# Reordering the start-up, the steady order and the last period of a fused layer's first part

**Trace summary.** How to read it: one execution, slowest core, us unless ns; L and a number is a source line. 1 busy time by engine, 2 the same in 40 slices (tenths; PEclk the granted TensorE clock), 3 DMA queues, 4 the chain that set the end, 5 groups by cost and what they waited for, 6 DMA issues and landing times. The chain is left out here.

```text
span 1060.0 us, 19336 instructions
## 1 busy us (share of the span) xinstructions
PE 945.3 (89%) x5800; PEld 840.6 (79%) x5800; DVE 793.9 (75%) x2393; ACT 590.9 (56%) x1175; POOL 544.2 (51%) x652
## 2 busy tenths in 40 slices
PE   2279999999999999875989999999998999973998
PEld 2269999999999999874568888888887888863787
DVE  2647777777777777663368999999997899972676
ACT  2036666666666666552546666777665677621342
POOL 2126666666666665453424555545544455432564
PEclk9589999999999999897989999999999999965899
DMA  3201311111111114002299999999999999982310
GB/s 128 80 21 31 41 41 40 40 40 42 45 45 42 42 42 160 16 16 76 29 123 145 155 155 153 155 154 154 155 145 135 150 156 148 139 104 91 120 60 21
DMA packets 134814, 96.32 MB, mean 91 GB/s; under 512 B 11208, under 2 KB 129104, under 8 KB 134096
## 3 DMA queue, kind: packets, MB, share of 16 engines
q1 hardware_dynamic: 133200, 91.20, 56.5%
q0 software_dynamic: 1536, 4.20, 1.4%
HBM read 31.92 MB, written 13.11 MB: 42 GB/s over the span
## 5 line engine op out<-in xcount | busy, mean ns | idle before, releaser
L300 POOL TENSOR_TENSOR gelu_lo<-gelu_out,gelu_hi 128x384 fp32r<-128x384 f32 x128 | 152.0, 1213 | 34.4 <-DVE gelu_hi L492 32.4
L898 POOL TENSOR_TENSOR B_decayed_u<-B_scan_in 128x512 f32<-128x512 f32 x48 | 62.1, 1294 | 89.6 <-DMA B_scan_in<-B_stage 77.9
L615 PE MATMUL psA<-x2T_hi,ternary_up 128*128 128x384 f32 x256 | 94.1, 368 | 10.6 <-DVE residual L595 10.4
L662 PE MATMUL psA<-ternary_down,gelu_hi 128*128 128x256 f32 x384 | 98.3, 293 | 5.0 <-POOL gelu_lo L300 4.1
L662 PE MATMUL psA<-ternary_down,gelu_lo 128*128 128x256 f32 x384 | 94.6, 284 | 0.0
L615 PE MATMUL psA<-x2T_lo,ternary_up 128*128 128x384 f32 x256 | 87.7, 343 | 0.0
L886 POOL TENSOR_TENSOR B_y<-B_scan_in,B_states 128x512 f32<-128x512 f32 x48 | 62.0, 1292 | 45.4 <-ACT B_states L957 45.4
L1134 PE MATMUL psB<-Win_hi,B_x_hi 128*128 128x512 f32 x192 | 83.6, 435 | 0.0
L1146 PEld LDWEIGHTS psB<-B_partial_dots,B_minus_same_batch 128*128 128x128 f32 x384 | 67.2, 196 | 20.3 <-DVE B_partial_dots L1030 9.0
L662 PEld LDWEIGHTS psA<-ternary_down,gelu_hi 128*128 128x128 f32 x384 | 73.3, 191 | 9.7 <-POOL gelu_lo L300 8.6
L1046 DVE SCALAR_TENSOR_TENSOR psB<-B_decayed_u,psB 128x128 f32<-128x128 f32 x192 | 68.0, 354 | 14.4 <-PE psB L1146 14.3
(11 more groups left out here) (248 smaller groups left out, 3345.5 us busy)
## 6 DMA issues: line engine op xcount, KB each, us to landing
B_scan_in<-B_stage SPq DMA_DIRECT2D x192, 256.0 KB, 7.9
patches<-in_patches SPq DMA_DIRECT2D x16, 384.0 KB, 3.2
B_residual<-layer_out SPq DMA_DIRECT2D x48, 128.0 KB, 5.0
out_dram<-B_residual SPq DMA_DIRECT2D x48, 128.0 KB, 4.7
C_raw<-in_experts SPq DMA_DIRECT2D x8, 768.0 KB, 4.2
layer_out<-residual SPq DMA_DIRECT2D x32, 128.0 KB, 1.8
layer_out<-residual SPq DMA_DIRECT2D x32, 64.0 KB, 2.0
weight_stage<-in_upT SPq DMA_DIRECT2D x1, 1024.0 KB, 6.0
```

Of the source, the lines that this page charges most:

```text
L300: nc.gpsimd.tensor_tensor(act_l[:, k, :], act[:, k % DEEP, :], act_h[:, k, :].bitcast(F32), ALU.subtract).then_inc(s["ffn_lo"], 1)
L615: last = nc.tensor.matmul(out, a, b, start=(n == 0), stop=(n == len(terms) - 1))
L662: last = nc.tensor.matmul(ps[:, 6 + k // 2, (k % 2) * D:(k % 2 + 1) * D], x[:, c, k * P:(k + 1) * P], dn_w[:, c, :], start=(c == 0 and x i ...
L898: nc.gpsimd.tensor_tensor(lu[:, j % 2], ring[:, j % R_RING, :, LAM, :], ring[:, j % R_RING, :, U, :], ALU.mult).then_inc(s["lu"], 1)
```

**Timings so far.**

| | before |
|---|---|
| median of 3 runs | 1056.12 us (1054.66 to 1063.71) |
| profiled execution, its own time | 1061.87 us |
| its span | 1060.0 us |
| PE busy | 945.3 us (89%) |
| VectorE (DVE) busy | 793.9 us (75%) |
| ScalarE (ACT) busy | 590.9 us (56%) |
| GpSimd (POOL) busy | 544.2 us (51%) |

**Reference program.**

```python
def reference(x, x_txt, ...):
    h = patches(x) @ W + b                                # 64 image tokens of each of 32 items
    h = concatenate([h, table[x_txt]], axis=1)            # and 128 text tokens
    h = h + attention(layernorm(h), wq, wk, wv)           # causal softmax
    h = h + ffn(layernorm(h), w_up, w_down)               # the first part ends here
    h = h + recurrent(layernorm(h), omega, Win, Wl, bl, Wv, bv, Wout)
    return h + experts(layernorm(h), ...)

def ternary_linear(x, w):                                 # ffn = ternary_linear, gelu, ternary_linear
    alpha = mean(abs(w))
    w_t = sign(w) * (abs(w) > 0.5 * alpha)
    rms = sqrt(sum(x * x, axis=-1)) / sqrt(d)
    return (x / (rms + eps)) @ w_t.T

log_lam = -8 * softplus(omega) * sigmoid(xi @ Wl.T + bl)  # in the recurrent part
```

**Change tried.**

- Ids, their gather, the first patches and both pieces of the patch weights are loaded first; then wq, wk, the bias, wv and both raw ternary weights in one go. The ternary weights go to `raw_l` and `raw_v`, which are free until period G-4.
- The first patches' high part is made before the weights' low parts, the second's right after the first layer-norm moments. The product of wq and wk follows the first patch product, and its split follows `apply1`.
- The sum of |w| and the signs are separate pieces: that of the up weights before the first embedding and at x's split; that of the down weights in period -1, after `apply1` and after `t_split`.
- The transposes of the probabilities (`pT`) go ahead of `up.0` and `up.1` in every period.
- Softplus moves from period -2 to periods G-2 and G-1, its vectors' load and store with it.
- In the last period the product of the square sums stands behind `add.7`, ahead of `x2T`, `down.2` and `max`.

```diff
+        MERGED = ps[:, 4, :].rearrange("p (a b) -> p a b", a=DC)
...
-        order = """ids_load exp gelu_table tok ternary.0 up.0 up.1 pT patch_split patch_load emb pT_split root1 gelu.0 gelu.1 v
-                v_split apply1 up.2 up.3 gelu.2 add.1 up.4 pv gelu.3 add.2 xT gelu.4 up.5 x_split ternary.1
-                gelu.5 up.6 add.3 up.7 gelu.6 gelu.7 exp_table t h1 root2 gather t_split add.4 add.5
+        order = """ids_load exp gelu_table tok merge pT up.0 up.1 patch_split patch_load emb pT_split root1 gelu.0 gelu.1 v
+                v_split apply1 qk_split abs_down up.2 up.3 gelu.2 add.1 up.4 pv gelu.3 add.2 xT gelu.4 up.5 x_split tern_up
+                gelu.5 up.6 add.3 up.7 gelu.6 gelu.7 exp_table t h1 root2 gather t_split tern_down add.4 add.5
                 down.0 down.1 score scale2 add.6 add.7 x2T down.2 max ss x2_split rscale
                 h2.0 h2.1 h2.2""".split()
         order = [(w.split(".")[0], int((w + ".0").split(".")[1])) for w in order]
         offset = {"up": 0, "gelu": 0, "add": 0, "down": 0, "ss": 0, "rscale": 0, "h2": 0, "tok": 2, "emb": 2, "root1": 2, "apply1": 2,
-                  "xT": 2, "x_split": 2, "t": 2, "t_split": 2, "score": 2, "max": 2, "ternary": 2, "patch_load": 4, "ids_load": 3,
+                  "xT": 2, "x_split": 2, "t": 2, "t_split": 2, "score": 2, "max": 2, "abs_down": 1, "tern_up": 2, "tern_down": 1, "merge": 2, "qk_split": 2, "patch_load": 4, "ids_load": 3,
                   "patch_split": 3, "gather": 3}
 
+        order_last = [w for w in order if w[0] != "ss"]
+        order_last.insert(order_last.index(("add", 7)) + 1, ("ss", 0))
+
         def run(eng, piece, prepare=None):
...
             for g in range(G - 4, G):
-                step(g, g % 2, g // 2)
-
-
-        chunks_of = {-3: (0, 1, 2)}
-        tern_of = {-2: (0, 1)}
+                step(g, g % 2, g // 2, order_last if g == G - 1 else order)
+
+
+        chunks_of = {-3: (0, 1)}
...
-        stage_in = [s["stage_in0"], s["stage_in1"]]
+        stage_in = [s["stage_in0"], s["stage_in1"], s["stage_in2"]]
         text_in = [s["text_in0"], s["text_in1"]]
         ids_in = [s["ids_in0"], s["ids_in1"]]
-        stage_half = [stage[:, 0:1024], stage[:, 1024:2048]]
+        stage_at = (0, 1024, 1536)
+        raw_tern = [W.raw_l[:].rearrange("p a b -> p (a b)"), W.raw_v[:].rearrange("p a b -> p (a b)")]
+        tern_in = [s["tern_in0"], s["tern_in1"]]
...
                 if g == -4:
+                    sp.dma_start(ids[:, 0, :], io["ids"][0]).then_inc(ids_in[0], 16)
+                if g == G - 4:
                     sp.dma_start(vec[:], io["vectors"]).then_inc(s["vec_in"], 16)
-                if g == 1:
+                if g == G - 1:
                     sp.wait_ge(s["c8"], 1)
                     sp.dma_start(W.rows[0].rearrange("(k m p) -> p k m", p=P, k=3), vec[:],
                                  allow_slow_non_contiguous=True).then_inc(s["rows_out"], 16)
                 if g == G - 4:
+                    sp.wait_ge(s["w_sum"], 4)
                     for a, b in ((W.raw_in, io["WinT"]), (W.raw_l, io["WlT"]), (W.raw_v, io["WvT"]), (W.raw_out, io["WoutT"])):
                         sp.dma_start(a[:].rearrange("p a b -> p (a b)"), b).then_inc(s["raw_in"], 16)
-                for n in chunks_of.get(g, ()):
-                    src, _, _, cols = chunks[n]
-                    if n >= 2:
-                        sp.wait_ge(s["w_lo"], n - 1)
-                    sp.dma_start(stage_half[n % 2][:, 0:cols], src).then_inc(stage_in[n % 2], 16)
                 if g == -3:
+                    def chunk(n):
+                        src, _, _, cols = chunks[n]
+                        sp.dma_start(stage[:, stage_at[n]:stage_at[n] + cols], src).then_inc(stage_in[n], 16)
+
+                    chunk(0)
+                    chunk(1)
                     sp.dma_start(wq, io["wq"]).then_inc(s["qk_in"], 16)
                     sp.dma_start(wk, io["wk"]).then_inc(s["qk_in"], 16)
                     sp.dma_start(bias_tok[:], io["tokb"]).then_inc(s["const_in"], 16)
-                for n in tern_of.get(g, ()):
-                    sp.wait_ge(s["w_lo"], 3)
-                    wait(sp, s["w_sum"], 2 * n)
-                    sp.dma_start(stage[:], tern[n][0]).then_inc(s["tern_in"], 16)
+                    chunk(2)
+                    for n in range(2):
+                        sp.dma_start(raw_tern[n], tern[n][0]).then_inc(tern_in[n], 16)
...
-                if kind == "ids_load":
+                if kind == "ids_load" and not (isinstance(n, int) and n == 0):
...
+            def prepare(g):
+                if g == -4:
+                    gather(0, 0, 0)
...
+                if kind == "gather" and not (isinstance(n, int) and n == 0):
+                    gather(n, sl, half)
...
-                if g == -2:
-                    sc.wait_ge(s["c1"], 1)
-                    nc.scalar.activation(soft[:, 1, :], soft[:, 0, :], ACT.Exp, scale=-1.0).then_inc(s["c2"], 1)
-                    sc.wait_ge(s["c3"], 1)
-                    nc.scalar.activation(soft[:, 3, :], soft[:, 2, :], ACT.Ln).then_inc(s["c4"], 1)
                 for n in chunks_of.get(g, ()):
-                    _, hi_, _, cols = chunks[n]
-                    sc.wait_ge(stage_in[n % 2], 16 * (n // 2 + 1))
-                    nc.scalar.activation(hi_, stage_half[n % 2][:, 0:cols], ACT.Copy).then_inc(s["w_hi"], 1)
-                if g == -3:
-                    sc.wait_ge(s["merge_ps"], 1)
-                    nc.scalar.activation(qk_h[:], SC[:, 0:DC * D].rearrange("p (a b) -> p a b", a=DC), ACT.Copy,
-                                         scale=float(D) ** -0.5).then_inc(s["qk_ready"], 1)
+                    chunk_hi(n)
+
+            def chunk_hi(n):
+                _, hi_, _, cols = chunks[n]
+                sc.wait_ge(stage_in[n], 16)
+                nc.scalar.activation(hi_, stage[:, stage_at[n]:stage_at[n] + cols], ACT.Copy).then_inc(s["w_hi"], 1)
...
+                if kind == "qk_split" and isinstance(n, int) and n == 0:
+                    sc.wait_ge(s["merge_ps"], 1)
+                    nc.scalar.activation(qk_h[:], MERGED, ACT.Copy, scale=float(D) ** -0.5).then_inc(s["qk_ready"], 1)
+                    chunk_hi(2)
...
-                if kind == "exp_table":
+                if kind == "exp_table" and isinstance(n, int) and n == G - 1:
+
+                    sc.wait_ge(s["c1"], 1)
+                    nc.scalar.activation(soft[:, 1, :], soft[:, 0, :], ACT.Exp, scale=-1.0).then_inc(s["c2"], 1)
+                    sc.wait_ge(s["c3"], 1)
+                    nc.scalar.activation(soft[:, 3, :], soft[:, 2, :], ACT.Ln).then_inc(s["c4"], 1)
+                    wait(sc, s["gelu_warmed"], G)
+                    nc.scalar.activation(warm_gelu[:], ones[:, 0:1], ACT.Gelu)
+                elif kind == "exp_table":
...
-            def ternary(n):
-
-                out = tern[n][2]
-                v.wait_ge(s["tern_in"], 16 * (n + 1))
-                nc.vector.tensor_reduce(abparts[:], stage[:].rearrange("p (a b) -> p a b", a=32), AX_X, ALU.add,
+            def abs_sum(n):
+                raw = raw_tern[n]
+                v.wait_ge(tern_in[n], 16)
+                nc.vector.tensor_reduce(abparts[:], raw.rearrange("p (a b) -> p a b", a=32), AX_X, ALU.add,
                                         apply_absolute_value=True).then_inc(s["w_abs_parts"], 1)
                 v.wait_ge(s["w_abs_parts"], n + 1)
                 nc.vector.tensor_reduce(absum[:, n:n + 1], abparts[:], AX_X, ALU.add).then_inc(s["w_abs"], 1)
+
+            def ternary(n):
+                raw, out = raw_tern[n], tern[n][2]
                 v.wait_ge(s["w_alpha_ps"], n + 1)
...
-            def softplus():
+            def softplus_arg():
                 omega = vec[:, 0, :]
                 v.wait_ge(s["vec_in"], 16)
                 nc.vector.scalar_tensor_tensor(out=soft[:, 0, :], in0=omega, scalar=-1.0, in1=omega, op0=ALU.mult,
                                                op1=ALU.max).then_inc(s["c1"], 1)
+
+            def softplus_one():
                 v.wait_ge(s["c2"], 1)
                 nc.vector.tensor_scalar(soft[:, 2, :], soft[:, 1, :], 1.0, None, ALU.add).then_inc(s["c3"], 1)
+
+            def softplus_rest():
+                omega = vec[:, 0, :]
                 v.wait_ge(s["c3"], 1)
...
             def prepare(g):
+                if g == G - 2:
+                    softplus_arg()
+                if g == G - 1:
+                    softplus_rest()
+                if g == -3:
+                    patch_hi(0)
+                for n in chunks_of.get(g, ()):
+                    chunk_lo(n)
                 if g == -2:
-                    softplus()
-                for n in chunks_of.get(g, ()):
-                    _, hi_, lo_, cols = chunks[n]
-                    v.wait_ge(s["w_hi"], n + 1)
-                    nc.vector.tensor_tensor(lo_, stage_half[n % 2][:, 0:cols], hi_.bitcast(F32),
```

(102 more changed lines are left out.)

**Estimate beforehand.** Bounds of the first part: loads and VectorE work in its first 83 us, TensorE in steady periods, a chain behind the last square sums at its end. 1056.1 - 9.5 - 7 - 1 = 1038.6; predicted 1038.5 us, range 1030 to 1048.

**Outcome.** Change in run time: -2.6%.

| | before | after |
|---|---|---|
| median | 1059.28 us (4 runs, 1054.66 to 1063.71) | 1033.32 us (4 runs, 1028.29 to 1039.63) |
| ratio | | 0.9737, 95% interval 0.9692 to 0.9781 |
| profiled execution / its span | 1061.87 / 1060.0 us | 1034.37 / 1032.6 us |
| PE busy | 945.3 us (89%) | 934.5 us (91%) |

The change made the kernel 26 us faster by the medians, 2.6% by the ratio.

A forecast was written before the change was run, and what follows sets the result against it.

The forecast's parts named there:

- start term: Start-up: with patches and both token weights loaded first, the first up product comes 9 to 10 us earlier, net.
- steady term: Steady periods: the probabilities' transposes fill up.0's wait for the residual, 10.4 us over 16 periods; 7 us counted as gain.
- end term: End of the first part: the last root chain hides under the last down products, 2 us; table loads take back 1.
- The load: Start-up: 3 MB must land before the up weights' sum; at 6 us per 1 MB, that sum ends at 23 us.
- The second patches: Start-up: they lie behind 4.5 MB, near 28 us; VectorE waits before the first normalisation, giving back up to 3 us.
- The down weights: Start-up: their signs now sit ahead of the second scaling, on the chain, giving back about 3 us.
- The rival: VectorE's start-up waits keep the embedding late; transposes delay up.0 0.7 us in 16 periods, 11 us; near 1062; within 1%: 0.12.
- two more table loads: Near the last periods: ScalarE's two additional table loads take back 1 us of the end's 2 us.

**Why the prediction held, and which step was mis-sized.**

The main cause of the 26 us is the start. With the new start alone, the steady order and the last period as before, the kernel took 1045.3 us against 1062.4, ratio 0.9854 (0.9786 to 0.9922). With the transposes of the probabilities alone moved ahead of the up products it took 1052.6 us, ratio 0.9924 (0.9883 to 0.9965). With the last square sums alone moved, the last stretch of the first part fell from 29.45 to 26.14 us. That stretch runs from the last low split of x2 to the recurrent part; the low split of x2 is VectorE's operation, one a period, that makes the low part of the feed-forward's input. The gains add within their intervals: 0.9854 times 0.9924 times (1 - 3.3 / 1060) is 0.975, and the whole change has 0.9737 (0.9692 to 0.9781). In the profiled executions they are 15.1 + 9.2 + 3.6 = 27.9 us at the start of the recurrent part, against 30.7 for the whole. Of the 2.8 us left, 2.5 are there at the first low split already (62.5 us with the whole change, 65.1 with the new start alone), where the same products ran at a granted clock of 0.91 in one and 0.67 in the other between 30 and 40 us.

**The time.** Forecast 1038.5 us, range 1030 to 1048; measured 1033.3, in the range. The gain was forecast less well: the terms summed to 17.5 us off 1056.1, while the medians differ by 26.0 us, as much as the low end of the range allows, and the first part became 30.7 us shorter in the profiled executions. The start term was well too small, the steady term and the end term a little. The gain was one and a half times the forecast one; the width of the range holds it, and not the sum.

**The start, said to be worth 9 to 10 us: the mis-sized step.** It measured 16.6 us at the first up product, with which the feed-forward begins (82.7 to 66.1). The mechanism was right: a serial chain of loads, the sum and signs of the ternary weights and the product of wq and wk. Undone one at a time in the changed kernel, putting that product back in front costs 6.2 us at the first embedding add and 5.5 at the first up product, making the signs of the up weights ahead of the first embedding add 4.7 and 5.6 us, and issuing the raw ternary loads only behind the first patch product 5.3 and 7.8 us. These costs overlap and do not add, and the second figure of each has a spread of its own: from the add to the up product five executions took 48.2 to 51.3 us. Three sizes in the forecast were off.
- The load. The forecast took the 6.05 us from the issue of 1 MB of up weights to their first reader (22.27 to 28.32) as the rate of a queue, some 175 GB/s, and so put the end of their sum at 23 us. But that load was not alone: 0.4 us ahead of it the second patches (384 KB) had been issued, and beside it GpSimd's gather of the text rows (256 KB) from 22.05 us on. All 1.7 MB in the 6.4 us from 21.89 us are 265 GB/s. In the changed kernel 3.1 MB issued from 2.42 us on were read from 14.85 us on, 253 GB/s, and the window from 10 to 20 us shows 266 GB/s. With the raw loads issued late, the same 1 MB, with no load issued in the 6 us ahead of it and 1 MB more behind it, was read 5.02 us after its issue. That what else was in flight made the difference is inferred from these rates. The sum of the changed kernel was ready at 17.4, 5.6 us sooner than forecast.
- The second patches, said to make VectorE wait for their load, up to 3 us, did not: their high part ran at 19.23 us, right behind the moments of the first layer norm. VectorE did idle 3.12 us before the first normalisation, where it had idled 1.45 us, but for another reason: GpSimd took the patches' low part (1.80 us) ahead of the root that the normalisation needs. From the moments to the normalisation the time grew by 2.1 us (1.77 to 3.87), so this term was near in size by luck.
- The down weights. In the kernel before their sum and signs stood between the split of the first x (the normalised embedding) and the first scores; VectorE did 6.7 us of work on them there (44.15 to 51.69 us), and PE waited 4.3 us for the sum before it could start the product that the scores need. That they left this stretch was not counted as a gain. From the low split of x to the first row maxima of the scores the time fell from 14.0 us (43.27 to 57.26) to 9.7 us (26.41 to 36.10). Of these 4.3 us, 2.9 lie ahead of PE's first product in the stretch (3.88 us to it before, 1.01 after), where the wait for the sum was. Another 1.45 us are the product of the scores, which ran at a granted clock of 0.59 before and 1.00 after (4.03 and 2.58 us). What comes back later was counted, at 3 us: from the first maxima to the first up product the time rose from 25.5 to 30.0 us, with the sum and signs of the down weights in the way there and the transposes ahead of the up product.

**The steady periods, said to give 7 us of the 10.4 that PE waits for the residual ahead of up products.** The rival, that the transposes of the probabilities, moved into that wait, only push the up products back by 0.7 us a period, fell: the distance from one low split to the next went from 25.75 to 25.10 us, and the same with the transposes alone (25.13). Over the 13 steady distances that is 8.5 us, and from first to last low split 8.6. The 7 came near by two errors that cancel. The 10.4 us were read as one wait that recurs over 16 periods, but only 5.3 us of them were: 13 waits of 0.37 to 0.46 us. The other 5.2 us were 2.59 us in each of the last two periods, and the last one kept it (2.57 us). Against that, a steady wait costs more than its idle time: 0.37 us of it made the step from one product to the next 0.66 us instead of 0.12. The last distance between low splits fell too, from 26.73 to 24.96 us, but it goes with the granted clock: 23.34 and 23.37 us in the two executions at 1.00, 24.70 to 25.48 at 0.93 and 26.65 and 26.73 at 0.87, so the kernel's part in it is not isolated. Of the gain some went into a new wait, that of the down products for the gelus' low parts on GpSimd, 6.3 us instead of 4.1 over the part.

**The end, said to give 2 us less 1 us for two more table loads.** The root chain of the last period (the read of the square sums, the root, the scale) now runs beside the last down product, as forecast, and that gave 3.3 us. There is one more table load near the end, three instead of two, and it costs nothing that shows: ScalarE had finished the softplus and its three table loads and still idled 1.14 us for PE before it split x2. The last line is that split, from ScalarE's timeline of the kernel after:

```profile
431.67 1.28 ACT L397 ACT_TABLE_LOAD   x1
432.96 0.20 ACT L397 ACTIVATE softplus<-softplus 128x4 f32<-128x4 f32 x1
433.18 1.28 ACT L399 ACT_TABLE_LOAD   x1
434.48 0.20 ACT L399 ACTIVATE softplus<-softplus 128x4 f32<-128x4 f32 x1
434.70 1.28 ACT L401 ACT_TABLE_LOAD   x1
435.99 0.20 ACT L401 ACTIVATE gelu_table_warm<-ones 128x1 f32<-128x1 f32 x1
437.34 0.81 ACT L430 ACTIVATE x2T_hi<-psA 128x768 fp32r<-128x768 f32 x1 [1.14 <-PE psA L663]
```

The period that holds it took 23.37 us in a run with this softplus and 23.34 us in one with the old one, both at a granted clock of 1.00, and 26.65 and 26.73 us in two at 0.87. What the softplus' old place cost at the start was not isolated; it is inside the 15 to 17 us of the start.

**Not explained by the change:** the untouched code behind the first part took 566.6 us after and 563.3 before, but from 556.2 to 566.6 over the eight profiled executions, with no order by kernel.

**What to carry to other kernels.**

Where a pipeline's fill is one chain, ask of each piece of set-up work who needs it first and put it right there, and issue loads ahead of any wait in the queue's own order: each of the three choices undone here cost 4.7 to 6.2 us at the first embedding add and some 5.5 to 7.8 us at the first up product, and two of them only moved work that another engine's time could hide. In a part that one engine bounds, look for a piece whose inputs are ready and put it into the wait that recurs: 0.65 us a period, from one word moved. Before a wait summed over the span is divided by its periods, look at it period by period: here half of it stood in the last two. Before a load's duration is taken as a rate, look what else was issued beside it; and judge a term of a few microseconds by its stage in the trace, since untouched code varies by 10 us here.

**What the runs showed of the hardware.**

- The granted clock after waits differs between executions of the same products. With the new start alone and with the whole change the products between 30 and 40 us ran at 0.67 and 0.91, which is a mix of the two levels, 1.2 and 2.4 GHz. In the kernel before it was 0.50, all at 1.2 GHz, from 30 to 50 us, after PE had stood still for 4.8 us and again for 9.4 us for the sum and the normalisation. The last full period of the first part took 24.96 us at 0.93 after the change and 23.37 us at 1.00 with the product of wq and wk moved to the front, though both have the same work in the same order there. The Trainium skill, page "TensorE: Matmul & The Clock Gate", section "HAM oscillation — how this bites in real kernels", says that waits for data between bursts of products bring the lower clock back; these rows agree.
- The last full period of the first part, with 130 products in every kernel, took 23.34 and 23.37 us at a granted clock of 1.00, 24.70 to 25.48 at 0.93, and 26.65 and 26.73 at 0.87.
- A short wait of PE costs more than its idle time: 0.37 us idle made a step of 0.66 instead of 0.12 us. The idle time is counted from a product's modelled end, 0.28 us after its start, while the next product in a stream starts 0.12 us after it: 0.28 + 0.37 is the 0.66 us within rounding.
